# Moving the auxiliary steps of a two-layer attention and mixing kernel, rotating in layer 1 alone, and normalising on POOL

**Profile.** One profiled execution on the slowest core, in us unless ns is written; L12 is line 12 of the kernel. 1 busy time (PEld: TensorE's weight loads), 2 busy tenths in 40 slices (PEclk: granted clock), 3 DMA queues, 4 the chain that ended last, 5 costly groups with the idle time before them and its releaser, 6 DMA issues.

```text
span 819.6 us, 17146 instructions
## 1 busy us (share of the span) xinstructions
PE 679.3 (83%) x5440; PEld 291.6 (36%) x5440; DVE 543.9 (66%) x2446; ACT 547.0 (67%) x1185; POOL 466.9 (57%) x844
## 2 busy tenths in 40 slices
PE   2359798889898888889898888889898888989864
PEld 0113233434343333434343333434333333434233
DVE  3266777775868587676868587676768676777220
ACT  2326778676777677676777678676777777777711
POOL 3263856483857567483857567483856657444321
PEclk9999998999989899999999899999989998989885
DMA  6352323222232323222232323222232323110200
GB/s 189 98 140 67 119 71 113 65 63 78 67 118 67 98 67 116 62 58 88 67 117 67 98 66 118 61 59 86 67 117 67 98 66 108 51 41 23 79 13 13
DMA packets 53498, 66.06 MB, mean 81 GB/s; under 512 B 5280, under 2 KB 38944, under 8 KB 53280
## 3 DMA queue, kind: packets, MB, share of 16 engines
q1 hardware_dynamic: 53408, 64.97, 28.1%
HBM read 29.03 MB, written 27.26 MB: 69 GB/s over the span
## 4 chain that ended last, share of the span: by engine, by line
PE 60%; POOL 12%; DVE 8%; issue 8%; ACT 7%; DMA 2%; SPq 2%; POOLq 0%; ACTq 0%; DVEq 0%
PE pv L377 17%; PE p L347 10%; PE p L363 6%; PE shared L405 5%; PE shared L449 4%; PE shared L457 3%; DVE spill L628 3%; POOL rstd L813 2%; PE shared L436 2%; PE shared L416 2%; POOL probs L792 2%; PE shared L442 2%; PE shared L464 2%; ACT probs L496 2%; DVE bn L641 2%
## 5 line engine op out<-in xcount | busy, mean ns | idle before, releaser
L628 DVE CUSTOM_DVE_ANT_0 spill<-p,causal 128x128 bf16<-128x128 f32 (+3 forms) x1024 | 444.9, 485 | 175.0 <-PE p L347 171.9
L496 ACT ACTIVATE probs<-p 128x512 f32<-128x512 f32 (+2 forms) x768 | 373.5, 528 | 72.8 <-PE p L363 69.7
L792 POOL TENSOR_SCALAR_AFFINE_SELECT probs<-probs 128x512 f32<-128x512 f32 x256 | 165.8, 656 | 245.0 <-ACT probs L496 222.3
L347 PE MATMUL p<-aug 48*128 48x128 bf16 (+3 forms) x1024 | 244.2, 320 | 37.7 <-DVE rmax L628 28.4
L363 PE MATMUL p<-aug 51*128 51x512 bf16 (+3 forms) x1024 | 232.0, 317 | 12.5 <-ACT probs L496 10.1
L377 PE MATMUL pv<-probs,v_aug 128*32 128x512 f32 (+3 forms) x2048 | 209.4, 484 | 0.0
L347 PEld LDWEIGHTS p<-aug 48*128 48x128 bf16 x1024 | 72.6, 96 | 238.6 <-DVE rmax L628 134.4
L628 DVE DVE_READ_ACCUMULATOR2_ANT rmax<- 128x1 f32 x1024 | 84.5, 83 | 0.1
L363 PEld LDWEIGHTS p<-aug 51*128 51x128 bf16 x1024 | 69.5, 95 | 34.5 <-ACT probs L496 24.9
L377 PEld LDWEIGHTS pv<-probs,v_aug 128*32 128x32 f32 x2048 | 41.6, 111 | 60.6 <-issue 51.0
L557 ACT ACTIVATE xn<-x_mid,nbias,rstd 128x128 f32<-128x128 f32 x64 | 31.2, 493 | 35.4 <-POOL nbias L817 31.8
(11 more groups left out here) (71 smaller groups left out, 698.0 us busy)
## 6 DMA issues: line engine op xcount, KB each, us to landing
aug<-terms SPq DMA_DIRECT2D x128, 192.0 KB, 3.8
terms<-parts SPq DMA_DIRECT2D x32, 384.0 KB, 3.2
terms<-parts SPq DMA_DIRECT2D x32, 256.0 KB, 3.2
qk_sw<-qk SPq DMA_DIRECT2D x30, 256.0 KB, 3.6
terms<-parts SPq DMA_DIRECT2D x32, 128.0 KB, 3.3
aug<-nmax_t SPq DMA_DIRECT2D x256, 3.0 KB
x_sb<-in_x SPq DMA_DIRECT2D x8, 256.0 KB, 5.7
out<-x_sb SPq DMA_DIRECT2D x8, 256.0 KB, 3.0
```

What stands on the lines that cost most here:

```text
L347: last = pe.matmul(out[:, n_, :], aug[row:row + TERM_ROWS, 0, pair, qt * P:(qt + 1) * P], aug[row:row + TERM_ROWS, 1, pair, 0:length], sta ...
L496: act.activation(dst, src, ACT.Exp).then_inc(exp_done, 1)
L628: last = dve.tensor_tensor_reduce(out=spill[:, g % 2, GH * P * (qt * (qt + 1) // 2) + j * length:GH * P * (qt * (qt + 1) // 2) + (j + 1) * ...
L792: pool.affine_select(out=blk, in_=blk, compare_op=ALU.is_ge, fill=0.0, base=0, pattern=[[0, GH], [1, P]], channel_multiplier=-1).then_inc( ...
```

**Starting point.**

| | before |
|---|---|
| time, median of 3 runs (lowest, highest) | 823.18 us (822.27, 826.36) |
| profiled execution: its own time, its span | 821.57 us, 819.6 us |
| mean granted TensorE clock | 0.925 |
| PE busy | 679.3 us (83%) |
| DVE busy | 543.9 us (66%) |
| ACT busy | 547.0 us (67%) |
| POOL busy | 466.9 us (57%) |
| chain that ended last, by engine | PE 60%, POOL 12%, DVE 8%, issue 8%, ACT 7%, DMA 2%, SPq 2% |

**Task.**

```python
# x is (8, 512, 128) float32; 16 heads of 8; layernorm over the last axis, eps 1e-5
x = x + attn_a(layernorm(x))     # scores / sqrt(8), causal softmax, output projection
x = x + ffn(layernorm(x))
x = x + attn_b(layernorm(x))     # the same with q and k rotated by position (rope), scale 1/sqrt(128)
x = x + ffn(layernorm(x))

def ffn(x):                      # x_prev: x one position earlier, zero at the first
    xr = mu_r * x + (1 - mu_r) * x_prev
    xk = mu_k * x + (1 - mu_k) * x_prev
    return sigmoid(xr @ W_r) * (square(relu(xk @ W_k)) @ W_v)
```

**Patch.**

- The steps at which the P·V product, the masks, the rounds on the `shared` bank and all auxiliary instructions are issued are set anew on every engine, as explicit tables; the order of the sends and fetches on the DMA queue changes too, and one more body (-3) is walked at the start.
- Layer 0 is no longer rotated: ScalarE writes q and k from PSUM into `qk_rot` with the scale, and the swap by DMA, the cosine product on VectorE and the two products on POOL are left to the units from 8 on.
- Both normalisations leave ScalarE for POOL, as a subtraction of the mean and a multiplication by the inverse deviation; `nmean` and `nbias` go.
- v is copied from PSUM into `v_aug`, which is now double-buffered by unit and laid out anew, in two ScalarE copies; the copy to `v_nat` and the four placements on POOL go.

```diff
-PV_AT = {2: 0, 5: 1, 8: 2, 10: 3}
-MASK_AT = {3: 0, 7: 1, 9: 2, 11: 3}
 
 ROUNDS = [
-    [(2, "attn_t", -2, 0), (4, "max_t", -1, 3), (5, "oproj", -2, 0)],
-    [(3, "fx_t", -2, 0), (5, "max_t", 0, 0), (8, "fk", -2, 0), (10, "fr", -2, 0)],
-    [(1, "xn_t", 2, 0), (4, "max_t", 0, 1), (7, "fv", -2, 0), (8, "qproj", 2, 0), (10, "kproj", 2, 0)],
-    [(1, "onat", -1, 0), (3, "max_t", 0, 2), (6, "onat", -1, 1),
-     (11, "vproj", 1, 0)],
+    [(3, "vproj", 0, 0), (4, "max_t", -1, 3), (6, "attn_t", -2, 0), (10, "oproj", -2, 0)],
+    [(3, "xn_t", 2, 0), (4, "max_t", 0, 0), (9, "fx_t", -2, 0), (11, "fk", -2, 0)],
+    [(3, "fr", -2, 0), (4, "max_t", 0, 1), (8, "fv", -2, 0), (11, "qproj", 2, 0)],
+    [(2, "onat", -1, 0), (4, "max_t", 0, 2), (7, "onat", -1, 1), (10, "kproj", 2, 0)],
 ]
 PER_UNIT = {"attn_t": 1, "max_t": 4, "oproj": 1, "xn_t": 1, "qproj": 1, "kproj": 1, "fx_t": 1, "fk": 1,
             "fr": 1, "onat": NAT, "fv": 1, "vproj": 1}
-FIRST_BODY, LAST_BODY = -2, UNITS + 1
+FIRST_BODY, LAST_BODY = -3, UNITS + 1
...
 def turned(v):
 
-    return v > 0
+    return v >= BATCH
+
+
+def turns(v):
+
+    return max(v - BATCH, 0)
 
 
...
 
-        def rope_table(v, k, side=None):
+        def v_operand(v, kt, g, j):
...
 
-                    sp.dma_start(rope[:, 4 * SEQ:8 * SEQ], rope_d).then_inc(rope_in, 16)
+                    sp.dma_start(rope[:, :], rope_d).then_inc(rope_in, 16)
                     for b in range(2, BATCH):
                         load_x(b, x_in[2])
                 fetch_terms(u, 1)
                 put_max(u - 1, 3)
-                send_terms(u + 1)
                 fetch_terms(u, 2)
                 put_max(u, 0)
                 fetch_terms(u, 3)
+                send_terms(u + 1)
                 put_max(u, 1)
-                swap(u + 2)
                 fetch_terms(u + 1, 0)
                 put_max(u, 2)
+                swap(u + 2)
 
             run(sp, body)
...
...
                 if kt == 0 and g % 2 == 0:
                     pe.wait_ge(o_out, due(pe, v * BANKS + g // 2))
 
+                if g == 0 and kt == 0:
+                    pe.wait_ge(taken["vproj"], v + 1)
...
...
                     for i in range(STEPS):
                         pass1(u, s, i)
                         pass2(*pass2_group(u, s), i)
-                        if i in PV_AT:
-                            times_v(*pv_group(u, s), PV_AT[i])
+                        if s == 0:
+                            if i == 1:
+                                times_v(u - 1, 1, 0)
+                            if i == 4:
+                                times_v(u - 1, 1, 1)
+                            if i == 6:
+                                times_v(u - 1, 1, 2)
...
-                    act.wait_ge(rope_c, due(act, v * 2))
+                    half = slice(side * SEQ, (side + 1) * SEQ)
+                    if turned(v):
+                        act.wait_ge(swap_in, turns(v) * 32)
+                        act.wait_ge(rope_c, turns(v) * 2)
+                        act.wait_ge(made[name], due(act, v + 1))
+                        act.copy(qk[:, half], shared[:, :]).then_inc(taken[name], 1)
+                    else:
+                        act.wait_ge(part0, v * 2)
+                        act.wait_ge(rest0, v * 2)
+                        act.wait_ge(made[name], due(act, v + 1))
+                        act.activation(qk_rot[:, half], shared[:, :], ACT.Identity,
+                                       scale=1.0 if side else DH ** -0.5).then_inc(taken[name], 1)
+                elif name == "vproj":
+                    act.wait_ge(pv_full, due(act, (v - 1) * GROUPS))
                     act.wait_ge(made[name], due(act, v + 1))
-                    act.copy(qk[:, side * SEQ:(side + 1) * SEQ], shared[:, :]).then_inc(taken[name], 1)
-                elif name == "vproj":
-                    act.wait_ge(v_copied, due(act, v * 4))
-                    act.wait_ge(made[name], due(act, v + 1))
-                    act.copy(v_nat[:, :, :, :].rearrange("p t h d -> p (t h d)"), shared[:, :]).then_inc(taken[name], 1)
+                    src = shared[:, :].rearrange("p (b s j d) -> p b s j d", s=2, j=GH, d=DH)
+                    for side in range(2):
+                        last = act.copy(v_aug[:, v % 2, :, :, 2 * side, 0:DH], src[:, :, side, :, :])
+                    last.then_inc(taken[name], 1)
...
             def body(u):
                 for s in range(SLOTS):
                     for i in range(STEPS):
-                        if i == 11:
-                            out_copy(*pv_group(u, s))
                         exps(*pass2_group(u, s), i)
-                        for step, name, dv, k in ROUNDS[s]:
-                            if step == i:
-                                take(u + dv, name, k)
-                        if (s, i) in ((0, 10), (0, 11), (1, 0), (1, 1)):
-                            normalise(u - 2, 1, x_mid, (i + 2) % STEPS)
-                        if (s, i) == (3, 11):
-                            cast_part(u + 2, 0, 0)
-                        if (s, i) == (0, 1):
-                            cast_part(u + 1, 0, 1)
-                        if s == 0 and i in (5, 7):
-                            cast_part(u + 1, 1, i // 2 - 2)
-                        if s == 1 and 4 <= i < 4 + TILES and active(u + 2):
-                            normalise(u + 2, 0, x_at(u + 2), i - 4)
+                        if s == 0:
+                            if i == 3:
+                                take(u, "vproj", 0)
+                            if i == 4:
+                                take(u - 1, "max_t", 3)
+                            if i == 6:
+                                take(u - 2, "attn_t", 0)
+                            if i == 10:
+                                out_copy(u - 1, 1)
+                        if s == 1:
+                            if i == 1:
+                                cast_part(u + 1, 0, 0)
+                                cast_part(u + 1, 0, 1)
+                            if i == 2:
+                                take(u + 2, "xn_t", 0)
+                            if i == 4:
+                                take(u, "max_t", 0)
+                            if i == 8:
+                                take(u - 2, "fx_t", 0)
+                                cast_part(u + 1, 1, 0)
+                            if i == 10:
+                                cast_part(u + 1, 1, 1)
+                        if s == 2:
+                            if i == 0:
+                                take(u - 2, "fk", 0)
+                            if i == 2:
+                                take(u - 2, "fr", 0)
+                            if i == 4:
+                                take(u, "max_t", 1)
+                            if i == 10:
+                                out_copy(u - 1, 3)
+                            if i == 11:
+                                take(u + 2, "qproj", 0)
+                        if s == 3:
+                            if i == 4:
+                                take(u, "max_t", 2)
+                            if i == 10:
+                                take(u + 2, "kproj", 0)
 
             run(act, body)
...
...
                 for s in range(SLOTS):
                     for i in range(STEPS):
                         row_max(u, s, i)
-                        for step, name, dv, k in ROUNDS[s]:
-                            if step == i and name == "onat":
-                                divide(u + dv, k)
-                        if s == 3 and i in (0, 1):
-                            rotate_cos(u + 2, i)
-                        if s == 0 and i == 5:
-                            add_attn(u - 2)
-                        if s == 0 and i in (6, 7) and active(u - 2):
-                            if i == 6:
-                                dve.wait_ge(taken["oproj"], due(dve, (u - 2) + 1))
-                            stats(u - 2, 1, x_mid, 2 * i - 12)
-                            stats(u - 2, 1, x_mid, 2 * i - 11)
-                        if s == 0 and i == 7:
-                            mean_var(u - 2, 1)
-                        if s == 2 and i == 8:
-                            use_gate(u - 2)
-                        if s == 0 and 1 <= i < 1 + TILES:
-                            first_stats(u + 2, i - 1)
-                        if s == 0 and i == 5:
-                            mean_var(u + 2, 0)
+                        if s == 0:
+                            if i == 4:
+                                mean_var(u + 2, 0)
+                            if i == 7:
+                                rotate_cos(u + 1, 1)
+                        if s == 1:
+                            if i == 1:
+                                add_attn(u - 2)
+                            if i == 2:
+                                stats(u - 2, 1, x_mid, 0)
+                                stats(u - 2, 1, x_mid, 1)
+                                stats(u - 2, 1, x_mid, 2)
```

(161 more changed lines are left out.)

65 lines of the change are left out of this document (24 added, 41 removed).

**Estimate beforehand.** TensorE was taken to set the pace, busy 285.02 of 320 us, leaving only its idle time, about 11%, to win. Sum: 823 - 23 (shared bank) - 9 (start) + 5 (layer 1 and clock) = 796 us, range 780 to 815.

**Outcome.** Faster: a run takes 4.8% less time than it did.

The changed kernel takes 781.56 us (median of 4 runs, 779.28 to 788.27) against 822.72 us before: a ratio of 0.952, 95% interval 0.948 to 0.956, or 41 us. 796 us were predicted.

A forecast was written before the change was run, and what follows sets the result against it.

The forecast's parts named there:

- The start: Ahead of unit 0's second pass: unit 1's rotation leaves the chain and the sending moves behind, 9 us off.
- The shared bank: TensorE's three largest waits on that bank, 34.8 us from 100 to 760 us: two thirds, 23 us, expected to go.
- VectorE's row maxima: TensorE's waits behind them, 26.6 us, expected to stay, as VectorE loses only eight units' cosine products.
- Layer 1: Back-to-back rotation products before a mask and maxima split: up to 1 us a unit; 5 us together with a lower clock.
- neither is full, and POOL is also rid of the v placement: POOL can take both normalisations from ScalarE, also losing layer 0's rotation; no separate size given.
- The clock: A busier TensorE may be granted a lower clock; 5 us for this and layer 1's rotation products together.
- The strongest way to slower: POOL's bursts delay maxima and masks 2 us in 16 units, 32 us; shared waits unchanged, about 846 us; slower: chance 0.07.

**Why the prediction was right, and where its sum was not.**

The prediction said 796 us, 780 to 815; measured were 781.6 us, 41 us under the kernel before. The direction and the range held, near the range's lower end. That the total came so close owes something to luck: the gain was put into waits of all sixteen units and lies almost wholly in the start and in layer 0, and a cost in layer 1 that was set too low met gains elsewhere that were set too low as well.

**The main cause.** A unit is one batch element in one layer. Of the 40 us by which the profiled span is shorter, 15.4 are won before the first-pass scores of the third unit begin (unit 2, counting from 0), and 22.1 in the other units of layer 0, 2 to 7; layer 1 and the end give 2.9. The gain in the units of layer 0 needs two parts of the change at once. The new order of the steps lets a unit run in 42 us instead of 46, but only where no rotation stands on POOL. With the rotation of layer 0 put back alone, the changed kernel takes 813.4 us; with the rotation taken out of layer 0 alone, the old order takes 807.5 us; both together 781.6 us. Over units 2 to 6 the two parts win 2.4 and 2.6 us alone and 19.8 us together. In the old order leaving out the rotation's products won at most 0.8 us a unit (46.3 to 45.5 over the four units ahead of any rotation), and TensorE's named waits stayed the same ones: the products were hidden behind them. In the new order they cost 3.4 us in each unit that has them (seven units of layer 1 in 318.7 us, and in 295.0 us with nothing rotated).

**The start: 9 us predicted, 9.3 measured where it was predicted.** The step was that unit 1's swap transfer and its two products (3.94 + 2 x 2.35 us) leave the chain ahead of unit 0's second pass of scores. That pass starts at 63.0 us before the change and at 53.7 after. The old order without the rotation of layer 0 starts it at 54.2 us, and the new order with it at 59.2, so either part helps alone, the rotation most. By the first pass of unit 2 the lead has grown to 15.4 us (11.7 with the rotation left out alone, 2.8 with the rest of the change alone); this growth was not in the sum.

**The shared bank: 23 us predicted out of 34.8.** These are TensorE's three longest waits for the one PSUM bank that all projections and transposes share. All 34.8 us went, and of the 26.6 us of waiting behind VectorE's row maxima, which I had expected to stay, 23 us went too. But two new waits of 44.6 us came in, on the copy of `xn_t` (the transposed normalised tiles), 24.5 us, and on POOL's normalised tiles, 20.1 us, and the sum had neither. Over five units of layer 0 TensorE's idle time fell from 27.9 to 15.9 us, of which 12.7 are the wait for POOL's tiles, and the stretch from 230.9 to 211.6 us. That this is the order and not the copy of v or the move of the normalisation is shown for each by itself: with v copied through POOL such a unit takes 42.1 us, with the normalisation on ScalarE 41.4. Which of the many moved steps carries it was only argued, from the waits. The remaining 7.3 us of that stretch are shorter busy time for the same matmuls at nearly the same clock (0.93, then 0.94), and no run takes them apart.

**Layer 1: the term that was mis-sized.** The prediction put 5 us on both the rotation's burst on POOL, "up to 1 us a unit", and a lower clock. With nothing rotated the kernel takes 753.2 us, so the rotation of layer 1 costs 28 us in all, 3.4 us a unit, and layer 1 won 0.8 us in seven units. The step that failed is "neither is full, and POOL is also rid of the v placement": it went by busy shares, POOL's being 57%. After the change POOL works from 459.4 to 476.2 us without a gap, and on to 483.5 us, with the maxima, two normalisations, the masks and both products in it, and six units of layer 1 have a run of 24 us or more. It costs POOL 0.80 us to normalise a tile, where ScalarE took 0.49. With the normalisation back on ScalarE the time falls to 764.6 us; so this part of the change cost 17 us. With only 1.2 us more POOL work in front of the burst, the copies of v, and a wait for ScalarE ahead of them, a rotated unit loses 1.5 us. A run without a gap does no harm by itself: the kernel before has one too, of 17.0 us (from 528.9 us), while none of TensorE's named waits between 100 and 760 us is over 1.2 us. What harms is what stands behind it. ScalarE, in order, waits 3.92 us for the second product, and the copy that frees TensorE's bank stands behind its cast. Moving the second product and its casts out of the way of that copy removed this wait and still did not help (791.5 us): TensorE waited for the transposes of the normalised tiles instead, 17.4 us in seven units, and for the exponentials, 10.8 us.

**The clock.** It was named, with too small a price and for another reason: the prediction feared that a busier TensorE might be granted less. The runs show the lower clock behind pauses and stretches in which TensorE had less to do. A pause of TensorE of 3.50 us is followed by 11.9 us at a mean granted clock of 0.57, and of the 23.7 us that the rotation costs over seven units 13.9 are longer matmuls and 9.8 idle time. A larger busy share did not lower it: with the normalisation on ScalarE TensorE was busy for 276.9 of the 302.0 us of the same seven units, against 284.8 of 318.7 after the change, and the clock was 0.94, against 0.90. The Trainium skill tells on "TensorE: Matmul & The Clock Gate", in the part on the HAM clock gate, that it is activity that releases the lower clock; the trace agrees.

**The end** hardly counts. From the first pass of unit 15 to the end the kernel takes 97.7 us instead of 99.6. Between the last additions that write `x_mid`, 13 to 15, the difference looks larger (63.1 us instead of 70.5), but the change moves that addition eight steps later in its body (the round of 48 steps that every engine walks once a unit), so the stretch begins later while the work is still full and ends later where little is left.

**The strongest way to slower** had the right mechanism (POOL's bursts delay TensorE by 2 us or more a unit) and the wrong condition, that the shared waits stay. TensorE waits 2.5 us for POOL's tiles in each of five units of layer 0, and the rotation costs 3.4 us in a unit of layer 1; the other gains outweighed both.

**What to carry to other kernels.**

Work on an engine that is off the critical path costs nothing only as long as the order hides it: price the removal of work and a new order together, as here the two brought 14.7 and 8.9 us alone and 41 us together. Before work is moved to an engine that is "57% busy", look at the timeline of the steps just ahead of what the bottleneck waits for there: what counts is the run without a gap, what stands behind it in order, and the duration of the same operation on the new engine. When two orders of steps are compared, line them up at work that keeps its place: an event that the change itself moves shifts gains from one stretch to another. And count a pause of TensorE of a few microseconds at more than its length, because the slower matmuls behind it come on top.

**What the runs showed of the hardware.**

A subtraction and multiplication by two per-partition scalars takes POOL 0.80 us on a tile of 128x128 float32, ScalarE 0.49 us with scale and bias, while POOL's plain copy of as many elements took 0.29 us in the kernel before. The Trainium skill's "GPSIMD Engine Reference", under "Engine selection", calls operations of one input roughly line-rate on GPSIMD; the copy may bear that out, the normalising tile, at 2.8 times the copy, does not.

Seven pauses of TensorE of 3.5 us each were followed by a mean granted clock of 0.57, 0.64 or 0.86 over 11.9 us; behind the one at 468.3 us it was 0.57, although TensorE worked for 11.19 us of the 11.9.
